# First attention: the gated bias added by VectorE to four tiles at once, in place of a one-row product per tile

## What was changed

The bias product and the nine GpSimd operations that prepare its row are gone. VectorE adds the gated bias, `bo_all`, to the four tiles of a group in `x_all` in one operation of 128 x 4 x 136, 16 times; the residual waits for that addition instead of for the logits.

```diff
-        def bias_parts():
-            pool.memset(ones_row[:], 1.0).then_inc(bias_step, 1)
...
-            pool.tensor_copy(bias_row[64:65], bias_rest[64:65]).then_inc(bias_step, 1)
-            pool.wait_ge(bias_step, 9)
...
-                if t == 2:
-                    pool.wait_ge(ext_sb, 7)
-                    bias_parts()
...
             if there(t - 4, TILES):
-                if t == 4:
-                    pe.wait_ge(bias_step, 9)
-                pe.matmul(projected, ones_row[:], bias_row[:], start=True, stop=False)
-                mm = pe.matmul(projected, heads_t[:], wo_all[:], start=False, stop=True)
+                mm = pe.matmul(projected, heads_t[:], wo_all[:], start=True, stop=True)
...
+        def add_bias(n):
+            four = slice(QUAD * n, QUAD * n + QUAD)
+            dve.wait_ge(xn_ready, QUAD * n + QUAD)
+            dve.wait_ge(l_sb, n + 1)
+            if n == 0:
+                dve.wait_ge(ext_sb, 7)
+            dve.tensor_tensor(x_all[:, four], x_all[:, four], bo_all[:].unsqueeze(1).broadcast_to([P, QUAD, XW]), ALU.add)\
+                .then_inc(bias_step, 1)
...
         def residual(t):
             dve.wait_ge(o_ps, t - 2)
-            dve.wait_ge(l_sb, (t - 4) // QUAD + 1)
+            dve.wait_ge(bias_step, (t - 4) // QUAD + 1)
...
                     x_stats(t - 5)
+                if (j == 0 and s) or t == 3:
+                    add_bias(s)
                 if j == 0 and m >= 0:
                     spreads(m)
```

More of the change, by code:

```diff
@@ L121, in layer0_and_experts @@
     heads = sb("a_heads", [P, HEADS, DH], F32)
-    bias_hi, bias_mid, bias_row = (sb(f"a_{n}", [65, XW], BF16) for n in ("bias_hi", "bias_mid", "bias_row"))
-    ones_row = sb("a_ones_row", [65, P], BF16)
-    bias_rest = sb("a_bias_rest", [65, XW], F32)
+    bias_rest = sb("a_bias_rest", [2, P], F32)
     std1 = diff1
```

## The computation

```python
# x, ctx: (128, 64, 128); 16 heads of 8 numbers
q = split_heads(layernorm(x) @ Wq + bq); k = split_heads(ctx @ Wk + bk); v = split_heads(ctx @ Wv + bv)
o = merge_heads(softmax(q k^T / sqrt(8) + mask) v)
x = x + tanh(g_xattn[0]) * (o @ Wo + bo)
# then 8 experts, each token sent to the best 2 by layernorm(x) @ router_w^T
```

## Where the time went without the edit

| what | value |
|---|---|
| median of 3 runs | 837.91 us (836.33 to 839.38) |
| the profiled execution's own time | 830.75 us |
| its span in the trace | 829.0 us |
| mean granted TensorE clock | 0.907 |
| busy, TensorE products | 693.3 us (84%), 6550 instructions |
| busy, VectorE | 712.2 us (86%), 1835 instructions |
| busy, ScalarE | 574.3 us (69%) |
| busy, GpSimd | 584.7 us (71%) |

### Its profile

The page is one execution under the profiler, slowest core; times in us unless marked ns, Lnnn a source line. Parts: engine busy times, 40 slices in busy tenths (PEclk is TensorE's granted clock), DMA queues, the critical chain, the costliest instruction groups (busy, mean ns, idle before and its releaser), DMA issues. The chain is left out here.

```text
span 829.0 us, 19684 instructions
## 1 busy us (share of the span) xinstructions
PE 693.3 (84%) x6550; PEld 544.3 (66%) x6550; DVE 712.2 (86%) x1835; ACT 574.3 (69%) x1176; POOL 584.7 (71%) x565
## 2 busy tenths in 40 slices
PE   6898889999999899889999999999827889467344
PEld 3676667777777667667887888888715677122143
DVE  3999999999999899969987888888736989799987
ACT  4466646676777676567777877877737877488565
POOL 4674478888888878885777777777749881488800
PEclk9899989999999999999999999999957999565569
DMA  9412932233233312396788999888559421000015
GB/s 245 118 66 84 150 103 93 96 113 115 94 117 110 109 56 104 128 297 175 245 292 274 300 309 292 293 286 289 167 178 359 132 87 62 16 1 0 1 46 159
DMA packets 95428, 127.69 MB, mean 154 GB/s; under 512 B 20528, under 2 KB 65152, under 8 KB 94304
## 3 DMA queue, kind: packets, MB, share of 16 engines
q1 hardware_dynamic: 85760, 108.00, 42.7%
q0 software_dynamic: 8672, 17.99, 6.1%
q10 hardware_dynamic: 896, 0.43, 0.2%
HBM read 82.76 MB, written 43.53 MB: 152 GB/s over the span
## 5 line engine op out<-in xcount | busy, mean ns | idle before, releaser
L572 POOL DMA_INDIRECT m_results<-a_probs,e_to x142 | 146.1, 1029 | 43.5 <-issue 32.2
L581 POOL TENSOR_TENSOR a_probs<-a_probs,a_top 128x1024 f32<-128x1024 f32 x64 | 122.1, 1908 | 53.0 <-DVE a_top L1633 52.3
L553 POOL DMA_INDIRECT m_tokens_to<-r_rows,r_place x128 | 133.7, 1044 | 34.3 <-issue 31.4
L783 ACT ACTIVATE room<-a_ps_s,e_bias 128x512 f32<-128x512 f32 (+1 forms) x160 | 102.2, 648 | 39.5 <-PE a_ps_s L1089 37.5
L700 ACT ACTIVATE a_probs_t<-a_ps_pt 128x512 f32<-128x512 f32 x128 | 69.7, 592 | 71.2 <-PE a_ps_pt L989 71.0
L1664 DVE TENSOR_TENSOR e_hp<-room,e_hp 128x512 fp32r<-128x512 f32 (+1 forms) x160 | 102.4, 640 | 5.5
L1662 DVE CAST e_hp<-room 128x512 fp32r<-128x512 f32 (+1 forms) x160 | 64.0, 400 | 25.4 <-ACT room L783 18.6
L1594 DVE TENSOR_TENSOR a_probs<-a_ps_s,a_mask 128x1024 f32<-128x1024 f32 x64 | 77.9, 1217 | 7.8 <-PE a_ps_s L870 7.3
L973 PEld LDWEIGHTS a_ps_o<-a_vals,a_probs_t 128*64 128x64 f32 x2048 | 68.2, 142 | 20.8 <-issue 20.1
L1633 DVE TENSOR_REDUCE a_top<-a_probs 128x16 f32<-128x1024 f32 x64 | 77.2, 1206 | 0.1
L973 PE MATMUL a_ps_o<-a_vals,a_probs_t 128*64 128x18 f32 x2048 | 74.2, 216 | 1.6 <-ACT wq L704 0.8
(11 more groups left out here) (396 smaller groups left out, 1924.8 us busy)
## 6 DMA issues: line engine op xcount, KB each, us to landing
e_weights<-m_weights_to SPq DMA_DIRECT2D x80, 512.0 KB, 5.1
m_weights_to<-r_parts SPq DMA_DIRECT2D x8, 1024.0 KB, 4.8
room<-m_tokens_to SPq DMA_DIRECT2D x31, 264.0 KB, 4.4
c_two<-m_results SPq DMA_DIRECT2D x3, 1536.0 KB, 11.5
a_ctx_in<-in_ctx_dram SPq DMA_DIRECT2D x17, 256.0 KB, 3.0
m_keys_t<-n_keys SPq DMA_DIRECT2D x16, 256.0 KB, 2.3
m_values<-n_values SPq DMA_DIRECT2D x16, 256.0 KB, 2.7
out_dram<-x_all SPq DMA_DIRECT2D x15, 256.0 KB, 2.3
```

What stands on the lines that cost most here:

```text
L553: pool.indirect_dma_start(tokens_to, bass.IndirectOffsetOnAxis(ap=place[:, k, q:q + 1], axis=0), rows[:, c % RING, q % CT, k, :], None).th ...
L572: pool.indirect_dma_start(results, bass.IndirectOffsetOnAxis(ap=to[:, v, r:r + 1], axis=0), y[:, v, r], None).then_inc(returned[v], 16)
L581: pool.tensor_tensor(probs[:, j], probs[:, j], top[:, j].unsqueeze(2).broadcast_to([P, HEADS, SEQ]), ALU.subtract).then_inc(shifted, 1)
L783: act.activation(h[:, c, at], ps_h[c][:, at], ACT.Gelu_apprx_tanh, bias=bias[:, n % ROWS, c:c + 1]).then_inc(h_sb, 1)
```

## Expected

The prediction took VectorE to bound the first attention: 10.2 us of additions, less 1.5 absorbed and 0.5 from GpSimd, made 8.2 us slower, 837.9 + 8.2 = 846.1 us. The range was 841.5 to 849.5 us, to hold 8 times in 10.

## Measured

Change in run time: +0.81%.

The changed kernel takes 842.12 us (median of 12 runs, 837.93 to 846.44), the kernel before 834.76 us (median of 12 runs, 830.59 to 839.38). The ratio is 1.0081 with a 95% interval of 1.0057 to 1.0106: slower by 0.0081 x 834.76 = 6.8 us, between 4.8 and 8.8.

The account below looks back on a forecast made before the run.

Parts of the forecast that it names:

- VectorE bounds the stretch, though TensorE shows the same busy time: First attention, 40 to 385 us: VectorE sets the pace, busy 315.81 us of 345; TensorE shows 315.09 but has time to spare.
- VectorE's instructions follow one another without gaps outside two waits: First attention: VectorE waits only for the projection (17 places, 8.8 us) and GpSimd (6, 6.8 us), otherwise runs without gaps.
- The additions cost 0.64 us each: 16 new 128x544 float32 additions on VectorE, estimated by size from a 128x512 one at 0.60 us: 10.2 us in all.
- The product costs TensorE 0.07 us: 64 one-row products leave TensorE, 4.5 us of its order; at most 1.2 us comes off the end, where VectorE waits.
- the GpSimd preparation at most 0.5 us: GpSimd loses nine small operations near tile 2, priced at half a microsecond at most.
- About 1.5 us of the additions are absorbed: Each addition gives TensorE a lead, so VectorE's 8.8 us of waits for the projection shrink by about 1.5 us.
- The strongest way to the other side: Rival: 15.6 us of VectorE waits absorb the additions, TensorE's 4.5 us come off, about 833.5 us; held unlikely, faster 0.05.
- The experts behind the attention move back with it: Behind the first attention: the experts begin after it and move back with it.
- The sum: Whole kernel: 10.2 - 1.5 - 0.5 = 8.2 us slower, 837.9 + 8.2 = 846.1 us.
- The place among the instructions of the step: In VectorE's program the additions stand between the residual and the maximum GpSimd waits for, so they lengthen the bounding engine.

## Afterwards

### Why the prediction was right, and which of its terms was not

The main cause: VectorE sets the length of the first attention, and each of the 16 new additions of 128x544 float32 holds it for 0.63 us, 10.1 us in all. In the profiles the first attention ends 9.1 us later with the additions than without. The kernel became slower by 6.8 us (ratio 1.0081, interval 1.0057 to 1.0106); 846 us were forecast from 837.9, 8.2 us slower. Point by point, where the stretch is the time from 40 us to the last residual addition of the first attention:

- *VectorE bounds the stretch, though TensorE shows the same busy time.* Shown. VectorE's idle time was 29.0 us before, 30.4 us after, and 31.8 us with every addition made twice, while the stretch went from 339.4 to 349.0 and 361.0 us. TensorE's idle time went 29.9, 35.7, 43.0 us. In eight profiles of six kernels VectorE's idle time stayed between 29.0 and 32.6 us. With every addition made twice the kernel took 1.0220 (1.0182 to 1.0258) of the time before, 18.3 us more, and the attention ended 11.2 us later than with one set, for some 12 us that the second set occupies. The prediction's words that VectorE's instructions follow one another without gaps outside two waits overstate it: the two waits are 15.6 of the 29 us.
- *The additions cost 0.64 us each, scaled by columns from a 128x512 addition, by start-to-start distance.* The trace has 0.63 us from start to next start. The record's own 0.707 us, 16 times, would have given 11.3 us.
- *The product costs TensorE 0.07 us, since the true product starts that long after it, and at most 1.2 us of it reach the end; the GpSimd preparation at most 0.5 us.* With neither products nor additions the ratio was 0.9989 (0.9968 to 1.0011), 0.9 us for both together. With products put back beside the additions the kernel took 842.67 us against 842.17 us without them on the same chip, 0.5 us. Both agree with a small price and neither fixes it, as their intervals are 2 us and more to each side. The 0.233 us of the products' records, 64 times, would be 14.9 us, and 64 distances of 0.07 us would be 4.5 us; the ratio with neither allows at most 2.7 us. The sum of the prediction left the 1.2 us out and took the 0.5 us whole.
- *About 1.5 us of the additions are absorbed, since each gives TensorE a lead and the waits for the projection shrink.* This step was not borne out. VectorE waited 8.8 us for the projection before and 11.1 us after; in a second profile of the changed kernel it was 11.0 us. But this wait was 13.5 and 9.4 us in two profiles of one kernel (additions and products together), and 8.3 us with every addition made twice, so that a growth is not shown either. What is shown is that 10.1 us of additions did not use up 8.8 us of waits. A reason can be read from the program, though no run isolates it: TensorE transposes a tile's heads only when VectorE has scaled them and taken the residual of the tile before, so that a later VectorE makes TensorE later as well.
- *The strongest way to the other side: the 15.6 us in which VectorE waits for the projection and for GpSimd take up the additions, and the kernel ends at 833.5 us.* Excluded by 842.12 us. These two waits together were 18.6 us after and 16.9 us with every addition made twice.
- *The experts behind the attention move back with it.* Shown: from the last residual addition to the end it took 449.6 us before and 449.8 us after.
- *The sum.* 8.2 us forecast, 6.8 us measured (4.8 to 8.8). The additions alone are worth 7.7 us by the changed kernel against the one with neither (1.0081/0.9989, a step across sets of runs that leaves 5 to 10 us open). Put on top of the kernel before, they measured 11.6 us (4 runs) and 7.0 us (6 runs). The profiles let the attention end 9.1 us later, of 10.1 us occupied. So it is not settled whether 1 to 3 us are saved somewhere or whether that is the spread of the runs. If they are saved, the waits that were named do not show it. Of the 4 us between the forecast 846.1 us and the measured 842.1 us, about 3 come from the base: 837.9 us was the median of 3 runs, 834.76 us that of 12.
- *The place among the instructions of the step*, between the residual and the maximum that GpSimd waits for. The forecast gave it no price, and none was found: with the addition behind the maximum the ratio was 1.0125 (1.0090 to 1.0160), no better than the 1.0081 in front of it.

The Trainium skill's page "Perfetto Trace Analysis", in "Identifying the Most-Contended Engine", says that matmul busy share is not a good measure of how close TensorE is to its roofline, and that for VectorE occupancy is a fair one. The rows agree on TensorE: each bias product has a record of 0.233 us, but the next product starts 0.07 us after it, and taking out 64 of them moved the end by 0.9 us. The page's reason is that pipelined instructions look smaller in the trace; here they look larger, and the measurement decides.

### What to carry to other kernels

Where two engines show the same busy share, add work to one and see whose idle time stays: here the engine that sets the pace kept its idle time, and the other's grew. A small product that TensorE issues right ahead of another costs at most the distance between their starts, 0.07 us here, and is not worth replacing by 0.16 us (0.63 us over four tiles) on the pacing VectorE. Work added to the pacing engine came through nearly whole (9.1 of 10.1 us and 11.2 of 12 us in the profiles), and moving it within its step gave nothing back. Where the change lies in one stretch, the end of that stretch in several profiles separates kernels better than the total time, which carries the spread of everything behind it.

### What was not expected of the hardware

The same kernel moved between sets of runs by as much as half of the effect: the median of the kernel before was 833.29 us in one set and 836.82 us in another, taken on different chips. The kernel with additions and products had the ratio 1.0139 in one set (4 runs) and 1.0084 in the next (6 runs), each beside the kernel before. Whether the chip or the few runs did it is open. In the profiles of these two the attention ended at 390.1 and 388.8 us, while the rest took 452.2 and 449.1 us, so that most of their difference lies outside the change. Effects under 0.5% in this kernel need the two versions side by side and more runs than four.

The addition of 128x544 usually took 0.70 to 0.72 us, but two of the 16 in the changed kernel took 0.79 and 0.80 us, with 0.71 and 0.72 us to the next start. With every addition made twice, the longest took 0.82 us, and the second addition of its pair started 0.85 us after it. The cause is open.
